# Attention of two row tiles moved into the rounds of the x loads of an eight-core transformer layer

## What was changed

Units 0 to 9 are cut into groups of one PSUM bank (62 groups; 40 of them tiles 0 and 1, the rest units 8 and 9), and from round 4 on one such group (`step`) stands between the pieces of the round's own work on TensorE, and its exp between ScalarE's: 39 groups in rounds 4 to 7, the others between the last query chains. To free banks, the x products rotate over three banks (a round uses two, and half of its first products wait for the norm of the round before); queries are made as columns (96 plain rows a head by `uq_nope`, 32 rope rows turned into the same bank by `uq_turn`) and copied by ScalarE in two halves; both sums of squares go into one bank and are reduced at once. The query squares of tiles 2 and later go from ScalarE to GpSimd, in halves between its casts. Units 0 to 9 are left unnormalised in place and are normalised later (`sums_order`). The first fold unit stands at group 76 of 314, and they follow each other by 3.7 groups instead of 4.

```diff
 class Pair:
-    def __init__(self, n, tiles, diag, first, last):
+    def __init__(self, n, tiles, diag, first, last, at0):
         self.n, self.tiles, self.diag, self.first, self.last = n, tiles, diag, first, last
+        self.at0 = at0
         self.width = max(o + w for _, _, o, w in tiles)
+
+
+LONE, SINGLE = 40, 62
 
 
 def attention_pairs():
     pairs = []
-    for i in range(OWN):
-        for g in range(NKV):
-            n = i * 4 + g
+    for n in range(4 * OWN):
+        i = n // 4
+        if n < 10:
+            runs = [([(4 * i, 0, 0, 512)], True), ([(4 * i + 1, 1, 0, 384)], True),
+                    ([(4 * i + 2, 2, 0, 256), (4 * i + 3, 3, 256, 128)], True)]
+            runs += [([(kt, 0, 0, 512)], False) for kt in range(4 * i)]
+        else:
             runs = [([(4 * i, 0, 0, 512), (4 * i + 1, 1, 512, 384)], True),
                     ([(4 * i + 2, 2, 0, 256), (4 * i + 3, 3, 256, 128)], True)]
-            for kt in range(0, 4 * i, 2):
-                runs.append(([(kt, 0, 0, 512), (kt + 1, 0, 512, 512)], False))
-            for r, (tiles, diag) in enumerate(runs):
-                pairs.append(Pair(n, tiles, diag, r == 0, r == len(runs) - 1))
+            runs += [([(kt, 0, 0, 512), (kt + 1, 0, 512, 512)], False) for kt in range(0, 4 * i, 2)]
+        for r, (tiles, diag) in enumerate(runs):
+            k = len(pairs)
+            at0 = k % 2 * 1024 if k >= SINGLE else 512 if k > LONE and k % 2 else 1536
+            pairs.append(Pair(n, tiles, diag, r == 0, r == len(runs) - 1, at0))
     return pairs
 
 
 PAIRS = attention_pairs()
 LAST_OF = {p.n: k for k, p in enumerate(PAIRS) if p.last}
-
...
-UNIT_AT = {28 + 4 * u: u for u in range(64)}
+assert LAST_OF[7] == LONE - 1 and LAST_OF[9] == SINGLE - 1
+
+
+UNIT_AT = {76 + 37 * u // 10: u for u in range(64)}
 SUM_AT = {}
 for _k in range(48):
-    _at = 20 + 16 * _k // 3
+    _at = 62 + 51 * _k // 10
     while _at in SUM_AT or PAIRS[_at].diag:
...
+def sums_order():
+    left, due, at, k = list(range(10)), list(range(10, 32)), {}, 70
+    while left or due:
+        if due and LAST_OF[due[0]] + 2 <= k:
+            at[due.pop(0)] = k
+            k += 3
+        elif left:
+            at[left.pop(0)] = k
+            k += 3
+        else:
+            k += 1
+    return at
...
+        BOUNDS = ((0, 1), (1, 2), (2, 5), (5, OWN))
+        BOUND_BANK = (7, 7, 7, 6)
+        BOUND_IN = {4: 0, 5: 1, 8: 2}
+
+        def pair_of(r):
+
+            return 2 * r % 3, (2 * r + 1) % 3
+
+        def first_tiles(r):
+            a, b = pair_of(r)
+            return (0, 1) if a < b else (2, 3)
+
+        def tile_at(r, j):
+            return sorted(pair_of(r))[j // 2] * 512 + j % 2 * 192
+
+        def own_at(r):
+            return pair_of(r)[0] * 512 + 384
+
+        def cqT_at(r):
+            return pair_of(r)[1] * 1024 + 768
...
+                    r_, k_ = n // 4, n % 4
+                    if r_ >= 2 and k_ == 2:
+                        ones(r_ - 2)
+                    if r_ >= 5 and k_ < 2:
+                        qsquare(r_ - 3, k_)
+
+                ones(6)
+                qsquare(5, 0)
+                qsquare(5, 1)
+                ones(7)
...
-                def main(r, k):
...
+                def main(r, k, part):
+
...
-                    if r >= 2 and k == 0:
-                        e.wait_ge(dve1, c("dve1", "cqT", r - 2))
+                    if k == 0 and part == "head":
+                        if r >= 2:
+                            e.wait_ge(dve1, c("dve1", "cqT", r - 2))
+                    elif k == 0 and r >= 1:
+                        e.wait_ge(dve1, c("dve1", "zA", r - 1))
                     n = 4 * r + k
...
+                    if part != "rest":
+                        e.wait_ge(pool1, c("pool1", "x", n))
+                    if k == 0:
+                        parts, tiles = range(4), [j for j in range(4) if (j in first_tiles(r)) == (part == "head")]
+                    else:
+                        parts, tiles = (range(2) if part == "head" else range(2, 4)), range(4)
+                    for q_ in parts:
                         dc = 4 * k + q_
-                        for j in range(4):
-                            if j == 2:
-                                e.matmul(ps[:, at0 + 384:at0 + 512],
-                                         ap3(xT[n % 6], q_ * 512, [[D, P], [4, P]]),
-                                         wdqb[:, dc * P:(dc + 1) * P], start=False, stop=dc == 15)
-                            o_ = at0 + (j // 2) * 512 + (j % 2) * 192
+                        for j in tiles:
+                            o_ = tile_at(r, j)
                             i = e.matmul(ps[:, o_:o_ + 192], xT[n % 6][:, q_ * 512 + j * P:q_ * 512 + (j + 1) * P],
                                          wdkvb[:, dc * 192:(dc + 1) * 192], start=dc == 0 and j % 2 == 0,
-                                         stop=dc == 15 and j == 3)
-                    i.then_inc(pe1, 1)
-                    c.up("pe1", "x", n)
+                                         stop=dc == 15 and j % 2 == 1 and j not in first_tiles(r))
+                            if j == first_tiles(r)[1]:
+                                o_ = own_at(r)
+                                i = e.matmul(ps[:, o_:o_ + P], ap3(xT[n % 6], q_ * 512, [[D, P], [4, P]]),
+                                             wdqb[:, dc * P:(dc + 1) * P], start=False, stop=dc == 15)
+                    if part == "rest":
+                        i.then_inc(pe1, 1)
+                        c.up("pe1", "x", n)
...
+                def uq_rope(r):
+                    e.wait_ge(dve1, c("dve1", "cqT", r))
+                    e.wait_ge(dve1, c("dve1", "kqred", r - 1) if r else c("dve1", "kr", 0))
+                    if r + 2 in BOUND_IN:
+                        e.wait_ge(act1, c("act1", "bexp", BOUND_IN[r + 2]))
+                    e.matmul(bank(7), cqT[r % 2][:], wuqb[:, 1536:2048], start=True, stop=True).then_inc(pe1, 1)
+                    c.up("pe1", "uqr", r)
+
+                def uq_nope(r, half):
+                    if half:
+                        e.wait_ge(act1, c("act1", "qc", r, 0))
+                    else:
+                        e.wait_ge(act1, c("act1", "kn", r))
+                    for h in range(8 * half, 8 * half + 8):
+                        o_ = 5 * 512 + h % 8 * P
+                        e.matmul(ps[0:96, o_:o_ + P], wuqb[:, 96 * h:96 * h + 96], cqT[r % 2][:], start=True, stop=True)
+
+                def uq_turn(r, half):
+
+                    if half == 0:
+                        e.wait_ge(dve1, c("dve1", "qrope", r))
+                    for h in range(8 * half, 8 * half + 8):
+                        o_ = 5 * 512 + h % 8 * P
+                        i = e.matmul(ps[96:128, o_:o_ + P], qtok[:, 32 * h:32 * h + 32], iden, start=True, stop=True)
                     i.then_inc(pe1, 1)
-                    c.up("pe1", "uq", r)
-
-                def qturn(r):
-                    e.wait_ge(dve1, c("dve1", "qrope", r))
-                    e.wait_ge(act1, c("act1", "uq", r, 2))
-                    for h in range(H):
...
+                def norms(j):
+
+                    if j <= 6:
+                        e.wait_ge(dve1, c("dve1", "kr", j + 1))
+                    elif j == 7:
+                        e.wait_ge(dve1, c("dve1", "qrope", 7))
+                    else:
+                        e.wait_ge(dve1, c("dve1", "kqred", 7))
+                    if j <= 7:
+                        e.wait_ge(act1, c("act1", "ksq", j))
+                        for g in range(NKV):
+                            i = e.matmul(bank(7)[32 * g:32 * g + 32, :], hones[:, 16:48], ksq[:, g * 512:(g + 1) * 512],
+                                         start=True, stop=j == 0)
+                    if j >= 1:
+                        if j <= 2:
+                            e.wait_ge(act1, c("act1", "qsq", j - 1))
+                        else:
+                            e.wait_ge(pool1, c("pool1", "qsq", j - 1, 1))
+                        for g in range(NKV):
+                            i = e.matmul(bank(7)[32 * g:32 * g + 32, :], hones[:, 0:32], qsq[:, g * 512:(g + 1) * 512],
+                                         start=j == 8, stop=True)
...
                 def scores(k):
                     p_ = PAIRS[k]
                     i_, g = p_.n // 4, p_.n % 4
-                    at0 = 1536 if k < EARLY and k % 2 else k % 2 * 1024
-                    if k >= 2:
+                    at0 = p_.at0
+                    if p_.first:
+                        e.wait_ge(act1, c("act1", "qc", i_, 1))
+                    if k == 0:
+                        e.wait_ge(dve1, c("dve1", "kr", 0))
+                        e.wait_ge(act1, c("act1", "kn", 0))
+                    elif k == LAST_OF[3] + 1:
+                        e.wait_ge(dve1, c("dve1", "kr", 1))
+                        e.wait_ge(act1, c("act1", "kn", 1))
+                    if 1 <= k <= LONE:
```

(281 more changed lines are left out.)

416 lines of the change are left out of this document (147 added, 269 removed).

## What the kernel has to compute

```python
# x: (2, 4096, 2048); 16 heads, 4 key groups, head size 128, value size 256
cq   = layer_norm(x @ w_dq)                       # 128 columns
q    = cq @ w_uq                                  # 16 heads x (96 plain + 32 rope)
ckv_kr = x @ w_dkv                                # 128 + 64 columns
ckv  = layer_norm(ckv_kr[..., :128])              # the latent z
k_rope = rope(ckv_kr[..., 128:])
kv   = ckv @ w_ukv                                # keys: 64 plain of 128; values
scores = q @ k.T / sqrt(128)                      # causal
attn = softmax(scores);  out = attn @ v;  return out @ w_o
# then x = layernorm(x + attention);  x = layernorm(x + feed_forward(x))
```

## The kernel as it stood

| | us |
|---|---|
| median of 3 runs | 1058.68 (1057.59 to 1059.59) |
| the profiled execution's own time | 1058.54 |
| its span, slowest core | 1057.0 |
| spans of the eight cores | 1051.4 to 1057.0 |
| TensorE matmul busy | 963.0 (91%) |
| VectorE busy | 678.1 (64%) |
| ScalarE busy | 476.1 (45%) |
| GpSimd busy | 264.8 (25%) |

### One profiled run, no edit

One profiled execution on the slowest core, in us unless ns is written; L12 is line 12 of the kernel. 1 busy time (PEld: TensorE's weight loads), 2 busy tenths in 40 slices (PEclk: granted clock), 3 DMA queues, 4 the chain that ended last, 5 costly groups with the idle time before them and its releaser, 6 DMA issues.

```text
span 1057.0 us, 16751 instructions; the slowest of 8 cores (1051.4 to 1057.0 us)
## 1 busy us (share of the span) xinstructions
PE 963.0 (91%) x5248; PEld 464.4 (44%) x5248; DVE 678.1 (64%) x989; ACT 476.1 (45%) x544; POOL 264.8 (25%) x140
## 2 busy tenths in 40 slices
PE   2677768898999999999999999999999999999996
PEld 2566634343333333334444444444444444444443
DVE  1278867787767666654888865555557997442444
ACT  1056677788998999994253111111111641000001
POOL 2455543122222122200010032222223224422200
PEclk9999979999999999999999999999999999999999
DMA  8999921788789879857778444444447714744033
GB/s 268 338 337 337 336 76 41 271 286 299 264 283 313 302 272 345 298 175 226 260 283 313 192 159 160 159 159 142 146 152 261 257 45 172 261 152 149 19 160 159
DMA packets 34498, 233.32 MB, mean 221 GB/s; under 512 B 3952, under 2 KB 4976, under 8 KB 6768
## 3 DMA queue, kind: packets, MB, share of 16 engines
q1 hardware_dynamic: 31536, 220.72, 59.8%
q10 hardware_dynamic: 2736, 10.49, 2.8%
q0 software_dynamic: 144, 1.05, 0.3%
HBM read 219.65 MB, written 12.58 MB: 220 GB/s over the span
## 4 chain that ended last, share of the span: by engine, by line
PE 67%; DVE 11%; DMA 11%; issue 6%; ACT 2%; POOL 2%; DVEq 0%; SPq 0%; ACTq 0%; POOLq 0%
PE ps L803 18%; PE ps L890 16%; PE ps L624 11%; DMA ring<-x_pc 10%; PE ps L648 10%; PE ps L860 4%; PE ps L749 3%; PE ps L664 3%; DVE ring L1154 2%; DVE sc L1195 1%; ACT e L1429 1%; POOL xT L415 1%; DVE hTi L1259 1%; DVE y L1181 1%; DVE yt L1181 1%
## 5 line engine op out<-in xcount | busy, mean ns | idle before, releaser
L1429 ACT ACTIVATE e<-ps,negB 128x1024 bf16<-128x1024 f32 (+2 forms) x288 | 289.1, 1043 | 39.1 <-PE ps L624 26.8
L469 POOL TENSOR_SCALAR wq<-ring 128x2048 bf16<-128x2048 int32 x64 | 127.1, 1996 | 408.6 <-DVE ring L1154 200.1
L803 PE MATMUL ps<-xqA,wq 128*128 128x512 bf16 x1024 | 222.0, 379 | 0.7 <-ACT xqA L1462 0.7
L624 PE MATMUL ps<-q,kf 128*128 128x512 bf16 (+1 forms) x576 | 166.4, 364 | 17.1 <-ACT e L1429 11.2
L890 PE MATMUL ps<-wq,hT 128*128 128x512 bf16 x768 | 165.9, 379 | 0.0
L648 PE MATMUL ps<-e,zt 128*128 128x512 bf16 (+1 forms) x576 | 162.9, 365 | 3.1 <-ACT e L1429 2.6
L803 PEld LDWEIGHTS ps<-xqA,wq 128*128 128x128 bf16 x1024 | 100.1, 98 | 120.8 <-issue 1.1
L1493 ACT ACTIVATE rl<-ps 128x512 f32<-128x512 f32 x64 | 38.2, 597 | 179.3 <-PE ps L803 163.5
L458 POOL CAST wob<-ring 128x2048 bf16<-128x2048 f32 x32 | 61.1, 1911 | 223.6 <-DMA ring<-wo_pc 99.7
L890 PEld LDWEIGHTS ps<-wq,hT 128*128 128x128 bf16 x768 | 75.1, 98 | 90.6
L749 PE MATMUL ps<-wp,q 128*128 128x512 bf16 x512 | 112.3, 379 | 0.0
(11 more groups left out here) (159 smaller groups left out, 991.4 us busy)
## 6 DMA issues: line engine op xcount, KB each, us to landing
ring<-w_pc SPq DMA_DIRECT2D x128, 1024.0 KB, 6.9
ring<-x_pc SPq DMA_DIRECT2D x32, 1024.0 KB, 14.4
ring<-wo_pc SPq DMA_DIRECT2D x32, 1024.0 KB, 9.5
out_own<-y SPq DMA_DIRECT2D x7, 1024.0 KB, 4.2
y<-x_own SPq DMA_DIRECT2D x5, 1024.0 KB, 8.2
y<-x_dram ACTq DMA_DIRECT2D x4, 1024.0 KB, 8.9
x_dram<-yt ACTq DMA_DIRECT2D x3, 1024.0 KB, 13.4
yt<-x_own SPq DMA_DIRECT2D x2, 1024.0 KB, 23.6
```

The source lines that it names most:

```text
L469: p.tensor_scalar(wq[n % 8][:], ringi[SLOT[("wf", n)]][:], 1.0, -1.0, op0=ALU.min, op1=ALU.max).then_inc(pool4_, 1)
L624: i = e.matmul(ps[:, at0 + o_:at0 + o_ + w], Kf[:, ko:ko + P], rhs, start=True, stop=not p_.diag)
L803: i = e.matmul(bank(bnk), wq[n % 8][:, k % 4 * 512 + b * P:k % 4 * 512 + (b + 1) * P], ap3(xqA, half * 4 * D + k * P, [[OWN * D, P], [D, 4 ...
L1429: a.activation(E[k % 3][:, 0:p_.width], ps[:, at0:at0 + p_.width], AF.Exp, scale=CSC, bias=negB[:, p_.n:p_.n + 1]).then_inc(act2, 1)
```

## Timing with the edit

Slower: a run takes 2.6% more time than it did.

The changed kernel takes 1084.62 us (median of 4 runs, 1084.05 to 1089.22) against 1058.13 us beside it: a ratio of 1.0258, 95% interval 1.0228 to 1.0289, slower by about 26 us. The prediction was 1039 us, 1023 to 1054. The profiled execution took 1084.3 us, its span on the slowest core is 1082.8 us (1074.1 to 1082.8 over the cores).

A forecast was written before the change was run, and what follows sets the result against it. Loads were taken to bound the x rounds before the change, waits the stage up to the first fold unit. 24 us less behind that unit, minus 2 and 4, saves 18 to 20: 1039 us, 1023 to 1054.

The forecast's parts named there:

- the stage that was to be emptied: Attention of tiles 0 and 1 and last two query chains, up to the first fold unit at 188.3 us; called bound by waits.
- That the rounds would take the attention at 16 to 17 us each, 14 us more in all: Rounds 4 to 7, 13.3 us before: loads no longer bound them, and the loads' end comes 14 us later, near 141.
- That what the change makes besides the groups and the queries would cost nothing: Rounds 4 to 7: ScalarE's estimate counted query copies, the square and ten exps a round; the bounds had no term.
- That from the x products to the first fold unit some 49 us would do: After loads end near 141: 23 single steps, about 30 us, and 14 double groups at 1.11 us; first unit about 190.
- That behind the first unit 24 us less 4 would be gained: Behind the first unit: 238 groups for 260, 24 us less; 4 us given back for closer units and ten deferred norms.
- The strongest way to the other side: Rounds 4 to 7: three-bank norm waits and TensorE-ScalarE lockstep stretch them to 23 us, 40 in all; 1064 us; slower 0.09.
- ScalarE's share of a round: Rounds 4 to 7: ScalarE busy an estimated 12 to 13 us in a 13.3 us round.
- attention's pace in the steady stretch: Steady attention: double groups at 1.11 us, from 90 exps in 100 us.
- that nothing changes behind attention: The part behind attention: the prediction gave it no term.

## Afterwards

### Why the prediction was wrong

The main cause of the 26 us is that rounds 4 to 7 of the x loads became 29.2 us longer (82.4 us for 53.2; the x products end at 162.7 us for 130.3), while the stage that was to be emptied did not get shorter (61.6 us for 58.0 from the x products to the first fold unit) and the stretch behind it gained only 10.3 us. The lengthening was taken apart by building the rounds up again, without the attention of tiles 0 and 1 first: 53.2 us in the kernel before; 53.8 with the x products on three banks and the queries as columns; 56.9 with the query squares on GpSimd; 66.5 with the bounds on the scores of tiles 0 and 1, which their exps need and which the change therefore makes in rounds 4 and 5; 82.4 with the groups of attention. These are the slowest core of each run; the medians over its eight cores are 53.5, 53.8, 56.9, 65.8 and 82.8 us.

- *That the rounds would take the attention at 16 to 17 us each, 14 us more in all.* This is the step that failed: they took 20.6 us on average, 29.2 us more in all. The estimate was one of busy times, 12 to 13 us of ScalarE and about as much or more of TensorE. ScalarE's came out, 12.5 us; TensorE was busy for 16.0 us a round, which alone fills the 16 to 17 us, and it still stood without a product for 4.6 us more. The 12.7 us that it had without a product before were not filled. With the early bounds left out, the groups added 17.3 us of TensorE's busy time and 19.8 us to the rounds (16.0 and 18.5 by the medians over the cores). TensorE took its products in the order of the program: while an x product waited for the norm of the round before (VectorE's statistics and normalised copies, which free the banks), 9.2 us in rounds 4 to 7, the groups listed behind it waited too. The estimate left out this chain, from a round's last product over VectorE's norm to the next product.
- *That what the change makes besides the groups and the queries would cost nothing.* I gave the bounds no term at all. The first exps need bounds for tiles 0 and 1 in the rounds; the change puts them between the statistics and the normalised tiles on VectorE, and a chain of 4.9 us became one of 9.1. Leaving the two bounds out shortened rounds 4 to 7 by 5.8 us in the complete changed kernel, and the kernel from 1084.6 to 1075.4 us; without the attention they cost 9.6 us of the rounds.
- *That from the x products to the first fold unit some 49 us would do (30 for 23 single groups with the last query chains and 15.5 for 14 double groups of two key tiles add up to 45.5; the rest had no term).* It took 61.6 us, 56.8 to 61.6 over the cores: the first double exp came at 202.2 us, 39.5 us after the last x product, and the 14 double groups took 22 us, behind the last bound and the first norms. The terms were paces of groups, but waits set the length of this stage: the kernel before, with tiles 0 and 1 left out and four double groups remaining, still needs 40.5 us there (some 4 of them, by an estimate, as the granted clock fell to 0.50). That also is why the move had little to win: in the kernel before these tiles cost 15.9 us, in the changed one 31.7.
- *That behind the first unit 24 us less 4 would be gained.* The direction held, and 10.3 us were gained; the term that was mis-sized is that for the deferred norms, the softmax normalisations of ten units that are put off to this stretch. With these 20 groups apart instead of three, this stretch took 6.1 us less; with eight of the ten left out, together with the attention of tiles 0 and 1, 12.7 us less.
- *The strongest way to the other side: waits for the norm on three banks, and a lockstep of TensorE and ScalarE, 40 us and 1064 us.* The wait for the norm was there (9.2 us of TensorE's time in rounds 4 to 7), but the three banks cost much only where the bounds made the norm late: without the attention, by the medians over the cores, the rounds took 65.8 us on three banks and 60.8 on four with the bounds, and 56.9 on three without them (53.8 with the squares back on ScalarE too, as in the kernel before). The lockstep did not show: with the exps left out and the bounds in place the rounds took 81.3 us for 82.4. With the bounds left out the scores still waited 8.3 us for exps in rounds 4 to 7; a kernel without both was not built. The 40 us named here for the rounds were more than the 29.2 measured, but this way still counted on the whole gain behind them, hence 1064 us and not 1085; that it lies nearer to the result is in part luck.
- What held: ScalarE's share of a round (12.5 us), attention's pace in the steady stretch (91 exps in 100 us), and that nothing changes behind attention (576.3 us for 576.2).

How the 29 us divide depends on the order: the bounds cost 9.6 us without the attention and 5.8 with it (9.0 and 7.5 by the medians over the cores). What was not tried is the changed kernel with another order of VectorE's operations, or with the squares moved back in the complete kernel; there TensorE did not wait for a cast in rounds 4 to 7, so the 3.1 us of the squares need not show.

### What to carry to other kernels

Before work is moved into a stage that waits for loads, follow one round's chain from engine to engine. Idle time is not yet room for work: here TensorE had 12.7 us without a product in four rounds, and the work put between its products filled none of it. Ask the same of the place that the work leaves; if a chain of waits sets its length (here 40.5 us with the work taken out), the work was partly free there, and the move has little to win. Count what the moved work needs earlier (here the bounds, 5.8 to 9.6 us of the rounds) as terms of their own. And read a difference on all cores before you name its cause: on the slowest core a fourth bank seemed to save 1.7 us of the rounds (64.8 for 66.5), over the eight cores it saved 5.

### What the runs showed of the hardware that was not expected

Operations of VectorE on one or four numbers a partition took over a microsecond when both inputs lie in SBUF and GpSimd is at work. GpSimd's timeline after, around the bound in round 5:

```profile
104.24 1.89 POOL L465 CAST xT<-ring 128x2048 bf16<-128x2048 f32 x1
106.09 1.89 POOL L458 TENSOR_TENSOR qsq<-q 128x1024 bf16<-128x1024 bf16 x1
107.92 1.89 POOL L465 CAST xT<-ring 128x2048 bf16<-128x2048 f32 x1
```

`kmx` began at 104.95 us and ended after 1.18 us at 106.13, where the cast ends (104.24 + 1.89); `ex` ended at 108.48 + 1.34 = 109.82 us, with the next cast at 109.81. In round 4 the same `kmx` fell between two casts, at 83.40 us, and took 0.16 us. The rope operations between them, with one input in PSUM, were not held up: the last four took 0.62 us at 107.95 us beside GpSimd's work, and 0.62 us at 56.81 us between two casts. In the kernel before, `ex` is larger, 20 numbers a partition, and took 0.19 us while GpSimd did nothing. So some 2 us of the 9.1 us chain are waits for GpSimd, an estimate from 1.18 us for 0.16 and 1.34 us for 0.19.

The Trainium skill, "SBUF — State Buffer", section "SBUF: two separate sides", states that VectorE and GpSimd share a pair of ports as an exclusive lock, and that a VectorE operation with two SBUF inputs waits out a GpSimd operation that reads SBUF and started first. The trace agrees, with 1.18 us for 0.16.

The granted clock differed between the cores of one execution in the same round, and so did its cost. Without tiles 0 and 1 and the early bounds, and with the squares back on ScalarE, round 5 took 14.9 us on the five cores where the clock was 0.89 and 13.3 us on the three where it was 1.00; TensorE was busy for 12.05 us there and 10.2 to 10.4 us here. With the squares on GpSimd the same round took 14.9 us at 0.89 and 14.5 us at 1.00, so a faster clock won little where GpSimd set the pace. Why the clock fell on some cores only, no run settles. In the changed kernel the clock of rounds 4 and 5 was 0.92 and 0.85 on the profiled core, before 1.00 in all four; how much of their length this is stays open, as round 4 took 21.3 to 23.6 us on the seven cores at 0.84 to 0.92 and 22.0 us on the one at 1.00.
